# The five GpSimd products of a complex recurrence's rotations moved to VectorE, with the first norm's statistics and the state split at later places

**Profile.** One profiled execution on the slowest core, in us unless ns is written; L12 is line 12 of the kernel. 1 busy time (PEld: TensorE's weight loads), 2 busy tenths in 40 slices (PEclk: granted clock), 3 DMA queues, 4 the chain that ended last, 5 costly groups with the idle time before them and its releaser, 6 DMA issues.

```text
span 2196.4 us, 27269 instructions
## 1 busy us (share of the span) xinstructions
PE 1960.0 (89%) x9058; PEld 1074.3 (49%) x9058; DVE 1709.6 (78%) x2368; ACT 1145.3 (52%) x1818; POOL 898.6 (41%) x520
## 2 busy tenths in 40 slices
PE   5551799999999999999999999999999999999998
PEld 4431345545454545555454545545454545545554
DVE  6869796987869596978869595978869595978832
ACT  5574645546363645546363645546363745446342
POOL 3334243443525262534435262534425162534432
PEclk9665899999999999999999999999999999999999
DMA  6421000101010010101000010001010010000000
GB/s 214 129 62 38 20 15 5 39 20 38 19 38 19 19 38 0 38 19 38 19 38 19 19 38 10 28 19 38 19 38 19 19 38 19 19 19 20 20 20 19
DMA packets 47207, 71.93 MB, mean 33 GB/s; under 512 B 6209, under 2 KB 14401, under 8 KB 47170
## 3 DMA queue, kind: packets, MB, share of 16 engines
q1 hardware_dynamic: 47170, 71.46, 9.5%
HBM read 54.67 MB, written 16.78 MB: 33 GB/s over the span
## 4 chain that ended last, share of the span: by engine, by line
PE 44%; DVE 26%; issue 14%; ACT 11%; POOL 3%; SPq 0%; DVEq 0%; ACTq 0%; DMA 0%; POOLq 0%
PE PG L444 10%; PE PU L444 10%; PE Y L454 9%; PE PX L386 8%; PE PX L309 6%; DVE rfg L1023 3%; DVE hb L1073 3%; ACT ev L575 3%; DVE hr L1078 3%; DVE ra L1011 2%; ACT hid L702 2%; DVE ph L959 2%; DVE z L926 2%; DVE h L941 1%; ACT hid L689 1%
## 5 line engine op out<-in xcount | busy, mean ns | idle before, releaser
L1214 POOL TENSOR_TENSOR hid<-hid 128x512 f32<-128x512 f32 x240 | 388.4, 1618 | 721.6 <-ACT hid L702 721.6
L444 PE MATMUL PU<-h,wgu 128*128 128x512 f16 x2048 | 505.4, 391 | 77.0 <-DVE hb L1073 77.0
L454 PE MATMUL Y<-wpr,hr 128*128 128x512 f32 x2048 | 570.8, 421 | 0.0
L444 PE MATMUL PG<-h,wgu 128*128 128x512 f16 x2048 | 491.9, 381 | 4.6 <-DVE h L941 2.5
L696 ACT ACTIVATE hr<-hb 128x512 fp32r<-128x512 f32 x256 | 161.1, 629 | 558.3 <-DVE hb L1073 558.0
L454 PEld LDWEIGHTS Y<-wpr,hr 128*128 128x128 f32 x2048 | 389.8, 191 | 106.0 <-issue 4.1
L444 PEld LDWEIGHTS PU<-h,wgu 128*128 128x128 bf16 x2048 | 198.4, 100 | 342.1 <-DVE hb L1073 113.2
L444 PEld LDWEIGHTS PG<-h,wgu 128*128 128x128 bf16 x2048 | 179.8, 98 | 261.7 <-issue 53.5
L1073 DVE SCALAR_TENSOR_TENSOR hb<-PU,hid 128x512 f32<-128x512 f32 x256 | 175.0, 684 | 150.2 <-PE PU L444 141.8
L689 ACT ACTIVATE hid<-PG 128x512 f32<-128x512 f32 x256 | 150.6, 588 | 241.7 <-PE PG L444 241.5
L1078 DVE TENSOR_TENSOR hr<-hb,hr 128x512 fp32r<-128x512 f32 x256 | 219.4, 857 | 71.5 <-ACT hr L696 71.5
(11 more groups left out here) (162 smaller groups left out, 2665.8 us busy)
## 6 DMA issues: line engine op xcount, KB each, us to landing
z<-in_L_attn_x_dram SPq DMA_DIRECT2D x32, 512.0 KB, 4.0
x1n<-in_L_attn_x_dram SPq DMA_DIRECT2D x32, 512.0 KB, 3.7
out_dram<-x1c SPq DMA_DIRECT2D x32, 512.0 KB, 2.8
x1c<-in_L_ffn_w_gate_up_dram SPq DMA_DIRECT2D x32, 256.0 KB, 3.7
x1c<-in_L_ffn_w_proj_dram SPq DMA_DIRECT2D x16, 256.0 KB, 3.4
x1n<-in_L_wmod_dram SPq DMA_DIRECT2D x3, 1024.0 KB, 5.2
xri<-in_L_wmod_dram SPq DMA_DIRECT2D x3, 1024.0 KB, 5.8
rfg<-in_L_attn_W_in_dram SPq DMA_DIRECT2D x1, 1024.0 KB, 8.4
```

Of the source, the lines that this page charges most:

```text
L444: last = mm(bank[:, :], wgu[:, k, up * H + hm * P:up * H + (hm + 1) * P], h2[:, p, k, :], start=k == p == 0, stop=k == KD - 1 and p == 1)
L454: last = mm(Y[j][:, :], hr[:, hm % 4, p, j * P:(j + 1) * P], wpr[:, hm, :], start=hm == p == 0, stop=hm == HM - 1 and p == 1)
L1214: G.tensor_tensor(ssum[:, :], ssum[:, :], sq[:, :], ALU.add).then_inc(sg["sum_done"], 1)
```

**Old kernel.**

- time, median of 3: 2200.17 us (2197.80 to 2201.04)
- profiled execution, its own time: 2198.32 us
- its span in the trace: 2196.4 us
- granted clock, mean: 0.955
- TensorE busy: 1960.0 us (89%)
- VectorE busy: 1709.6 us (78%)
- ScalarE busy: 1145.3 us (52%)
- GpSimd busy: 898.6 us (41%)

**Computes.**

```python
h = layernorm(x) * (1 + ca) + sa
x_h = h @ W_in + b_in
gate_x, gate_a = sigmoid(blockdiag(x_h, Wg_x)), sigmoid(blockdiag(x_h, Wg_a))
log_a = -8 * gate_a * softplus(a_real);  angle = a_imag * gate_a
x_r, x_i = sqrt(1 - exp(2 * log_a)) * gate_x * (x_h halves)
h_t = exp(log_a + 1j * angle) * h_{t-1} + (x_r + 1j * x_i)      # over positions
x = x + ga * (concat(h.re, h.im) @ W_out + b_out)
g, u = split((layernorm(x) * (1 + cb) + sb) @ ternary(w_gate_up).T)
x = x + gb * (rmsnorm(silu(g) * u) @ ternary(w_proj).T)
```

**Modification.** All five products of 128 x 1024 that GpSimd did in the recurrence are done by VectorE. VectorE's steps are laid out again over the tiles: the first norm's statistics (`norm_stats`) go from hm 5 to hm 10, its `norm_rstd` and GpSimd's `root` from hm 10 to hm 11, the state split from hm 10 to hm 11 on VectorE and from hm 9 to hm 10 on ScalarE.

```diff
 # ScalarE
-                    if a2 and hm == 9:
+                    if a2 and hm == 10:
                         split_state(0)
                         split_state(1)
 # VectorE
+                def input_i():
+                    V.tensor_tensor(xi, xi, ra[:, :, :], ALU.mult).then_inc(sg["vi_ready"], 1)
+
                 def rotate_in(which):
+                    dve.wait_ge(sg["vr_ready"], a + 1)
+                    dve.wait_ge(sg["vi_ready"], a + 1)
                     if which:
-                        dve.wait_ge(sg["vi_ready"], a + 1)
+                        V.tensor_tensor(by_seg(rg), phase, by_seg(xr), ALU.mult).then_inc(sg["ui_sin"], 1)
                         V.tensor_tensor(ra[:, :, :], rb[:, :, :], xi, ALU.mult).then_inc(sg["ui_cos"], 1)
                     else:
                         dve.wait_ge(sg["cos_ready"], a + 1)
-                        dve.wait_ge(sg["vr_ready"], a + 1)
+                        dve.wait_ge(sg["sin_ready"], a + 1)
                         V.tensor_tensor(rd[:, :, :], rb[:, :, :], xr, ALU.mult).then_inc(sg["ur_cos"], 1)
+                        V.tensor_tensor(by_seg(rf), phase, by_seg(xi), ALU.mult).then_inc(sg["ur_sin"], 1)
...
-                def rotate_out():
-
-                    dve.wait_ge(sg["gr_ready"], len(seg) * (a + 1))
-                    V.tensor_tensor(rd[:, :, :], rb[:, :, :], rf, ALU.mult).then_inc(sg["hr_cos"], 1)
-                    dve.wait_ge(sg["gi_ready"], len(seg) * (a + 1))
-                    V.tensor_tensor(ra[:, :, :], rb[:, :, :], rg, ALU.mult).then_inc(sg["hi_cos"], 1)
+                def rotate_out(which):
+
+                    if which:
+                        dve.wait_ge(sg["gi_ready"], len(seg) * (a + 1))
+                        V.tensor_tensor(by_seg(xr), phase, by_seg(rg), ALU.mult).then_inc(sg["hr_sin"], 1)
+                        V.tensor_tensor(ra[:, :, :], rb[:, :, :], rg, ALU.mult).then_inc(sg["hi_cos"], 1)
+                    else:
+                        dve.wait_ge(sg["gr_ready"], len(seg) * (a + 1))
+                        V.tensor_tensor(rd[:, :, :], rb[:, :, :], rf, ALU.mult).then_inc(sg["hr_cos"], 1)
+                        V.tensor_tensor(by_seg(xi), phase, by_seg(rf), ALU.mult).then_inc(sg["hi_sin"], 1)
...
                         if hm == 5:
+                            input_i()
                             rotate_in(0)
-                    if a1 and hm == 5:
+                        if hm == 6:
+                            add_in(0)
+                            rotate_in(1)
+                        if hm == 7:
+                            scan(0)
+                            add_in(1)
+                        if hm == 8:
+                            scan(1)
+                        if hm == 9:
+                            rotate_out(0)
+                            rotate_out(1)
+                        if hm == 10:
+                            add_out()
+                    if a1 and hm == 10:
                         dve.wait_ge(sg["x_in"], 16 * B * (b + 1))
                         norm_stats(0, z, b, "ln1")
-                    if a2:
-                        if hm == 5:
-                            rotate_in(1)
-                        if hm == 6:
-                            add_in(0)
-                            scan(0)
-                        if hm == 7:
-                            add_in(1)
-                            scan(1)
-                        if hm == 8:
-                            rotate_out()
-                        if hm == 9:
-                            add_out()
-                        if hm == 10:
-                            split_state(0)
-                            split_state(1)
-                    if a1 and hm == 10:
+                    if a2 and hm == 11:
+                        split_state(0)
+                        split_state(1)
+                    if a1 and hm == 11:
                         norm_rstd(0, b, "ln1")
-                    if a1 and hm == 11:
                         norm_polish(0, b, "ln1")
                         norm_apply(0, z, "z1_ready")
 # GpSimd: input_i, rotate_in and rotate_out are removed, with their calls
-                    if a1 and hm == 10:
+                    if a1 and hm == 11:
                         root("ln1", 0, b, LN * b + NT + 7)
...
-                        if hm == 5:
-                            rotate_in(0)
-                        if hm == 7:
-                            rotate_out(0)
-                        if hm == 8:
-                            rotate_out(1)
...
-                    if a2 and hm == 4:
-                        input_i()
-                    if a2 and hm == 5:
-                        rotate_in(1)
```

More of the change, by code:

```diff
@@ L1214, in add_squares @@
                     G.tensor_tensor(ssum[:, :], ssum[:, :], sq[:, :], ALU.add).then_inc(sg["sum_done"], 1)
[L1216 to L1241, removed]
                 def residual(j):
```

**Forecast.** VectorE was taken to set the pace in tiles 4 to 11, the path being the state split before the output projection. Per chunk 1.3 us later, plus 1.4, less 0.6, gave +2.1; 14 chunks +29 us: 2229 us, range 2184 to 2254.

**Effect.** Slower: a run takes 1.9% more time than it did.

| | before | after |
|---|---|---|
| time, median of 4 runs each | 2198.99 us | 2240.39 us (2239.07 to 2242.16) |
| ratio | | 1.0187 (95% interval 1.0174 to 1.0199): slower |
| span in the trace | 2196.4 us | 2240.4 us |
| granted clock, mean | 0.955 | 0.931 |
| VectorE / GpSimd busy | 1709.6 / 898.6 us | 1690.3 / 683.9 us |

VectorE took over 80 products and is busy for 19 us less; GpSimd is busy for 215 us less; and yet the kernel is 41.4 us slower. For each hidden tile VectorE does two operations: `hidden`, the product that frees the bank of the up product, and `hidden_lo`, a subtraction ahead of the down product.

A forecast was written before the change was run, and what follows sets the result against it.

The forecast's parts named there:

- VectorE sets the pace from tile 4 to 11, and its total hardly falls: Hidden tiles 4 to 11: up matmuls wait for VectorE; per chunk 10.2 us contention goes, 5.0 returns, 6.0 of products comes.
- The square sums hold VectorE up in five tiles: GpSimd's square sums, about 1.0 us each, now meet VectorE's products in five tiles: 5.0 us back.
- The split ends later, 44.3 instead of 43.0 us after `hidden(4)`: State split before the output projection: contention, products, square sums and two later operations make it end 1.3 us later per chunk.
- the 0.75 us taken off for the rstd steps: VectorE near the state split: the rstd steps go behind it, so 0.75 us no longer stands ahead.
- TensorE idles in one piece and pays 1.4 us for the clock: Before the output projection: TensorE idles several us in one piece, priced at 1.4 us by an earlier slow matmul group.
- 0.6 us of waiting ahead of the second half goes: Output projection: 0.6 us of waiting before its second half disappears.
- The sum: Per steady chunk: later split, clock price and saved waiting net +2.1 us, +29 us in 14 chunks.
- The other side: Square sums mostly beside operations that don't contend: up to 4 us of VectorE time a chunk goes, near 2182 us; faster 0.30.

**Why the prediction came out right, and where two terms were off.**

The main cause of the 41.4 us: with the later places in VectorE's list, TensorE idles for 7.59 us in one piece ahead of the output projection of every chunk, waiting for the state split; the granted clock falls, and the projection's first half takes 7.45 us instead of 4.99. With that idle time filled with useless matmuls, and nothing else altered, the kernel took 2204.96 instead of 2240.39 us, so 35.4 us of the loss is the clock. The idle time comes in one piece because VectorE, which runs its list in order, has 9.9 us of work between the product that lets the last up product ahead of the projection start and the end of the split, where it had 2.9 before. The moved products are not the cause: with them alone, in the old order, the kernel took 2200.04 us against 2199.27 before.

The prediction was 2229 us (2184 to 2254) with a chance of 0.63 for slower; 2240.39 was measured. The direction and the chain that leads to it were right; of the loss, forecast at 29 us, a third was missed, in a clock term that was too small and a deduction that had no ground. Both erred to the same side, and the range of 70 us was wide enough for them. Step by step (`hidden(4)` is VectorE's product of hidden tile 4, where the stretch begins; the square sums are GpSimd's, one for each hidden tile):

- *VectorE sets the pace from tile 4 to 11, and its total hardly falls, since contention that goes pays for the products that come.* Held for the total: forecast were 10.2 us of contention a chunk gone, 5.0 back and 6.0 of products added, together +0.8 us; by the timelines it is +0.6 (the split's end moved by 1.77 us, 1.2 of it by the two operations of tiles 10 and 11 that now stand ahead of it). Not every up product waited before, as the prediction has it: four of seven did (tiles 6, 7, 9 and 10), and after the change none waits for a microsecond.
- *The square sums hold VectorE up in five tiles.* They did so in all seven, by about 1.0 us each: in tiles 4, 5, 6 and 9 a product, in tile 10 the copy of the recurrence's carried state, 128 x 4 (1.05 us instead of 0.17), in tiles 7 and 8 one of the four parts of a scan (1.71 and 1.72 us instead of 0.72). The scans had paid the same before (1.69 and 1.57 us in tiles 6 and 7), so leaving them out on both sides did not change the sum.
- *The split ends later, 44.3 instead of 43.0 us after `hidden(4)`.* Held in sign, too small: 44.80 us, measured the same way (1172.91 to 1217.71). The step that failed is the 0.75 us taken off for the rstd steps: in the kernel before they began at 1197.98, when the split had just ended, so nothing stood ahead of it that could go. Without that deduction the forecast is 45.0. The projection started 1.61 us later, not 1.3; before, it had begun straight behind tile 11's up product, 0.46 us after the split, and now it begins 0.30 us after it. What stands ahead of the split counts one for one: with the statistics (2.46 us) moved behind it, the start came 2.38 us earlier.
- *TensorE idles in one piece and pays 1.4 us for the clock.* This term was mis-sized: it measured 2.46 us (7.45 - 4.99). It was priced by one slow group of eight matmuls in the kernel before, whose next group was hit too (2.67 us on a down product that takes 2.22 elsewhere). In that kernel the slow groups stood where VectorE set the pace (`hidden(7)` began 2.0 us after the slow up product had ended), so their price was hidden; with the products alone moved, the one chunk whose group there ran at full clock was no shorter than the others (123.28 us against 123.23). Ahead of the projection the price is paid in full.
- *0.6 us of waiting ahead of the second half goes.* Held: 2.77 to 2.06, 0.7 us.
- *The sum.* Forecast 1.3 + 1.4 - 0.6 = 2.1 us a chunk; measured 1.61 + 2.46 - 0.71 = 3.36, against 126.30 - 122.98 = 3.32 by the chunk's length. With the two terms put right the forecast's sum would be 2.1 + 0.75 + 1.06 = 3.9, above the measured one; the rest is products and contention (0.2), the start that had not followed the split at once (0.16) and the second half (0.1). The 14 chunk lengths between the first and the last of the 15 projections with a feed-forward beside them add up to 44.8 us more than before; the two spans differ by 44.0.
- *The other side, 2182 us if the square sums fall beside operations that don't contend.* It did not come: in all seven tiles the square sum met an operation that it held up.

The change has three parts: the products, the later places of the norm's steps and of the split, and the recurrence's steps one tile later. They don't add. The second alone, with the products still on GpSimd, took 2282.17 us, 83 us more than before; the products alone cost nothing; all together cost 41. The third has no run of its own. In the old order the statistics stood in tile 5 beside the first half of GpSimd's second product and were not slowed by it. Moved out, they leave that product to hold up a two-input operation instead (`hidden_lo(5)`, VectorE's subtraction of tile 5, 2.65 us instead of 0.68), where the product is not moved off GpSimd as well.

On the ports the Trainium skill, "SBUF — State Buffer", section "Who interferes with whom", says that a VectorE instruction with two SBUF inputs contends with a GpSimd instruction that reads SBUF, and that one with a single SBUF input outside the 2-port modes doesn't. The trace agrees: the four statistics, one input each, took 2.46 us both beside GpSimd's square sum and product in tile 5 of the kernel before and with GpSimd idle in tile 10 of the changed one, while `hidden_lo`, two inputs, took 2.86 us beside a product on GpSimd and 0.68 without one. Not every operation with one input went free: that copy of 128 x 4 took 1.05 us beside a square sum in the changed kernel and 0.17 with the products alone moved, where no sum ran beside it.

**What to carry to other kernels.**

Price an idle stretch of TensorE with the clock that comes after it, and look at whether the slow matmuls stand on the path: here 2.46 us a chunk at low clock came to 35 us of 41. Work on another engine that nobody waits for soon (here a norm's statistics for the chunk after) belongs behind, not ahead of, what TensorE waits for; moving the statistics behind the split alone took the kernel from 2240.39 to 2206.93 us. And when operations leave an engine because of contention, ask what had run beside what is left: an operation that doesn't contend is worth keeping beside one that does (here its move gave back 0.17 us of 2.46).

**What the runs showed of the hardware.**

The length of an idle stretch did not decide alone whether the clock fell. With the norm's steps and the split later and the products left on GpSimd, TensorE idled for 2.42 to 2.44 us ahead of tile 7's up product in all 15 chunks. In every third of them the group then took 3.44 to 3.46 us, in the ten others 1.90:

```profile
308.02 3.46 PE L444 MATMUL PU<-h,wgu 128*128 128x512 f16 x8 [2.43 <-DVE hb L1073]
...
821.88 1.90 PE L444 MATMUL PU<-h,wgu 128*128 128x512 f16 x8 [2.42 <-DVE hb L1073]
```

In the kernel before, idle times of 2.42 to 2.59 us at this place were followed by a slow group in all 15 chunks (2.43 to 3.58 us; first row: the granted clock of one, 0.55). With the products alone moved, 2.84 to 3.65 us of idle time were followed by a slow group in 13 of 14 chunks, and in one by full clock (second row):

```profile
1171.78:1175.10 3.32, 3.32 (x9) 1.47 (x10) 3.21 (x3) 2.12 (x4) 1.71 (x1) 0.55 0.00 0
```

```profile
1173.00:1174.90 1.90, 1.90 (x9) 1.05 (x10) 1.79 (x3) 1.90 (x4) 0.62 (x1) 1.00 0.00 0
```

No run here shows why. The first half of the projection was slow in all 14 chunks of the changed kernel with 7.4 to 7.6 us of idle time ahead of it (7.77 to 8.29 us instead of 5.34), as after 5.22 (6.7 to 8.2 us) and after 4.25 (6.8 to 8.3 us).

The other surprise was how far contention reaches: beside a product of 3.35 us on GpSimd a VectorE operation of 0.68 us lasted 2.86 us, and a square sum of GpSimd that takes 1.27 us alone took 2.24 in tile 5 of the changed kernel:

```profile
1180.75 2.24 POOL L1224 TENSOR_TENSOR hid<-hid 128x512 f32<-128x512 f32 x1 [3.63 <-ACT hid L702]
```

It began 0.12 us after a product of VectorE (1180.63 to 1181.86) and ended 1.13 us after that product; VectorE's next one, begun at 1181.77, ended 1.08 us after the sum. As these starts and ends read, each engine waited for the other's whole operation. It is not always a turn each: with the products alone moved, tile 8's square sum took 4.92 to 5.01 us in all 15 chunks. In the chunk shown it began at 1186.49 and ended at 1191.42, 1.13 us after the last of four products and a `hidden_lo` that VectorE did one behind the other (1185.07 to 1190.29), none of them slowed (1.21 and 0.68 us). No run shows what decides which engine waits.
